# Narrow attention scores as plain fp32 products of two heads at once, with spare matmuls ahead of them, in a four-layer fp32 kernel

## The chip, the core and the metric

One core of a Trainium2 chip runs the whole program. The metric is device time in microseconds (us) of one execution; the kernel before is given by the median of three runs.

## What is computed

Four token sequences of 256 x 256 (batch 4, 256 tokens, width 256) pass through four layers, with a second input of 4 x 256 x 128 as context. All data are fp32. Layers 0 and 3 are gated attentions over the context (16 heads of 64) with a feed-forward net behind. Layer 2 mixes in a "memory" attention of one head. Layer 1, which the change touches, is, cut to its attentions:

```python
x = rms_norm(hidden_states, ln_in_w)
mixed = jnp.where(vm, x @ v_qkv, x @ l_qkv)
q, k, v = (heads(t, 16, 16) for t in jnp.split(mixed, 3, axis=-1))
q, k = apply_rotary(q, k, position_ids, l)
ctx = sdpa(q, k, v, causal=True)                  # 16 heads of 16
hidden_states = residual + jnp.where(vm, ctx @ v_dense, ctx @ l_dense)
ci = rms_norm(hidden_states, ln_post_cross_w)
cq = heads(ci @ cq_w, 16, 8)
ck, cv = (heads(t, 16, 8) for t in jnp.split(encoder_outputs @ ckv_w, 2, axis=-1))
cctx = sdpa(cq, ck, cv, causal=False)             # 16 heads of 8
hidden_states = hidden_states + cctx.reshape(b, l, CC) @ cdense_w
```

`sdpa` is the softmax of q k / sqrt(d), times v.

## The kernel before

A loop of two iterations (`ITERS`) each takes two sequences ("slots", `SLOTS`) through all layers. Every engine has its own program, written out at build time from one list of steps that `schedule()` makes: TensorE runs `matrix_order`, VectorE, ScalarE and GpSimd run the steps of theirs in `vector_order`. So each engine's order is fixed, and each waits on semaphores. Phases: 0 and 4 are the wide attentions ("x"), 1 is self attention, 2 is cross attention, 3 the memory attention; 5, 6 and 10 are the nets.

`attention()` goes through 32 items (2 slots x 16 heads). At step i it issues the scores of head i, the exponentials of head i-1, the transposes of the probabilities of head i-4 (`LAG_T`), and, after every fourth, the products with the values of four heads, 7 behind (`LAG_O`). In the text: S is a head's scores, T its transposes (three of 128 x 128 in self attention, where the upper triangle is left out, four in cross attention), V the values of four heads. S goes to four PSUM banks in turn (`RINGS`), T to three others, V to one.

- `wait_scores_bank` (L585): S of head n waits until head n-4 has left its bank. In self attention VectorE's masking (L1161, which also takes the row's extreme for the exponential and writes the scores to SBUF) frees the bank; in cross attention VectorE only takes the maximum (L1167), and the bank is free after ScalarE's exponential (L994).
- After every second V of self attention, and every fourth of cross attention, VectorE takes the reciprocal of the row sums and divides (L1206 to L1212). This stands in VectorE's queue ahead of the next head's masking.
- `paired_scores` (L593): in the wide attentions two heads are computed at once, in the upper and the lower half of the array's rows; the pair waits for both banks.
- Self scores (L627) are one product of 64 rows in a rounded fp32 type (fp32r): q and k are split into a rounded part and a rest, and stacked as four (`rotary`, L1234 to L1262). Per slot and half of the tokens, 16 transposes (`stackT`, `turn`, L751) bring them to the layout for scores, copied out by ScalarE as fp32r.
- Cross scores (L635) do the same with 32 rows; q is split by `qsplit` (L1288 to L1293), k by `ksplit`.

Before self attention TensorE goes through four pieces of `qk` and `v` products, with the `stackT` of the piece before behind each. Before cross attention stands a chain for two slots: `out` (L742, `w_dense`), norm on VectorE, `hT` (four transposes), ScalarE's copy with the gains, `cq`, `qsplit`, `stackT`.

Of the kernel before, what the change touches and what calls it, by code (L numbers as in the profile page):

```python
# [23 lines left out]
F32R = mybir.dt.float32r  # L24
# [6 lines left out]
P = 128  # L31
# [5 lines left out]
H = 16  # L37
# [22 lines left out]
def schedule():  # L60
# [37 lines left out]

    def norm(phase, s):
        step("stats", phase, s)  # L100
        step("norm", phase, s)

    def onward(last, last_phase, phase, filler=()):
# [10 lines left out]
        for f in filler:  # L114
            step(*f)
        step("hT", phase, 0)
# [36 lines left out]
    for n in range(len(tiles) + 1):  # L153
# [50 lines left out]
NO_BANK = {"stats", "norm", "rotary", "ksplit", "qsplit", "probs", "fuse", "out_rest", "ff2_rest"}  # L204
# [19 lines left out]
def fused_layers(  # L224
# [28 lines left out]
    for order in (matrix_order, vector_order):  # L253
        seen = {}
        for step in order:
            seen[step[0]] = seen.get(step[0], 0) + 1
            assert nth.setdefault(step, seen[step[0]]) == seen[step[0]]

    with ExitStack() as ctx:
# [53 lines left out]
        for s in range(SLOTS):  # L313
# [12 lines left out]
            qs.append(place(f"qs{s}", [P, 8, T], F32R, at=big))  # L326
            ks.append(place(f"ks{s}", [P, 8, T], F32R, at=big + 8 * KB))
            qc.append(place(f"qc{s}", [P, 4, T], F32R, at=big))
            kc.append(place(f"kc{s}", [P, 4, T], F32R))
# [20 lines left out]
        q_tmp = place("q_tmp", [P, 2, H, 4, SD], at=probsT_at)  # L350
        k_tmp = place("k_tmp", [P, 2, H, 2, 2, SD], at=probsT_at + 8 * KB)
        rot_a = place("rot_a", [P, 2, H, SD], at=probs_at)
        rot_b = place("rot_b", [P, 2, H, SD], at=probs_at + 2 * KB)
        kc_tmp = place("kc_tmp", [P, SLOTS, TT * H, 2, 2, CD], at=probsT_at + 8 * KB)

        qc_tmp = [place(f"qc_tmp{s}", [P, TT * H, 4, CD], at=slot_at[s] + 8 * KB) for s in range(SLOTS)]
        qc_raw = [place(f"qc_raw{s}", [P, TT * H, CD], at=slot_at[s] + 12 * KB) for s in range(SLOTS)]
# [121 lines left out]
        split_no = {step: n + 1 for n, step in enumerate(st for st in vector_order if st[0] in ("ksplit", "qsplit"))}  # L479
# [88 lines left out]
        def _(pe):  # L568
# [24 lines left out]
            def paired_scores(phase, s, hd):  # L593
# [4 lines left out]
                if hd % 4 == 0:  # L598

                    wait_drained(pe, ("qproj", phase, s, hd // 4))  # L600
                    wait_drained(pe, ("kproj", phase, s, hd // 4))
# [8 lines left out]
            def scores(phase, s, hd):  # L610
                kind = PHASES[phase]
                if kind == "x":
# [6 lines left out]
                if kind == "self":  # L619
                    if hd == 0:  # L620
                        for u in range(8):
                            wait_drained(pe, ("stackT", phase, s, u))
                    head = head_of(phase, hd)
                    j, r = head // 2, slice(64 * (head % 2), 64 * (head % 2) + 64)
                    for t in range(TT):
                        n = (t + 1) * P
                        last = mm(S[:, t, 0:n], qs[s][r, j, t * P:(t + 1) * P], ks[s][r, j, 0:n], start=True, stop=True)  # L627
                elif kind == "cross":
                    if hd == 0:
                        for u in range(2 * TT):  # L630
                            wait_drained(pe, ("stackT", phase, s, u))
                    head = head_of(phase, hd)
# [751 lines left out]
```

## Time and profile before

| what | us |
|---|---|
| median of 3 runs | 1055.39 (1053.78 to 1061.71) |
| span of the profiled execution | 1056.3 |
| TensorE busy with matmuls in it | 968.7 (92%) |
| VectorE busy | 523.5 (50%) |
| ScalarE busy | 503.1 (48%) |

The profiled execution stands in its span, 0.1% above the median. A busy TensorE is not TensorE at its peak: matmuls overlap, so the time from one start to the next counts, and the granted clock of a stretch (1.00 is 2.4 GHz, 0.50 is 1.2 GHz) says how fast the array ran. Times in the trace are from the start of the span.

### The profile page before, as it was taken

The numbers are of one execution on the slowest core, as the hardware profiler recorded it, in microseconds if no ns is written. First come the engines' busy times: TensorE is split into PE (matmuls) and PEld (weight loads), VectorE is DVE, ScalarE is ACT, GpSimd is POOL, SyncE is SP. The second block draws the span as 40 slices with busy tenths as digits, with TensorE's granted clock in tenths as the row PEclk, the third lists the DMA queues.
The fourth block names the chain that finished last, engine by engine and source line by source line (L and its number), as shares of the span: only waits on it lengthen the run. The fifth ranks groups of instructions, "written<-read, shape, count | busy, mean of one in ns | idle before, by whom it ended". The sixth has DMA issues, their size and how long they took to land.

```text
span 1056.3 us, 16567 instructions
## 1 busy us (share of the span) xinstructions
PE 968.7 (92%) x5840; PEld 722.4 (68%) x5840; DVE 523.5 (50%) x1861; ACT 503.1 (48%) x1310; POOL 37.3 (4%) x56
## 2 busy tenths in 40 slices
PE   4998999998989999899979989999889899898998
PEld 3765886566658776667856658766666687676676
DVE  2198246576554214594122963466755431148920
ACT  2597213664651024793335962157467210449921
POOL 3000100000000001000000010000000000010000
PEclk9999999697999999999989999998979999999999
DMA  7210313000000020000322003310000000200022
GB/s 238 99 54 2 113 35 133 1 2 1 1 1 1 1 80 1 1 1 2 120 65 81 2 1 120 113 48 2 2 1 2 2 1 0 80 1 1 2 75 75
DMA packets 25398, 41.14 MB, mean 39 GB/s; under 512 B 2496, under 2 KB 18960, under 8 KB 25312
## 3 DMA queue, kind: packets, MB, share of 16 engines
q1 hardware_dynamic: 22656, 33.25, 9.3%
q0 software_dynamic: 912, 3.51, 1.0%
q10 hardware_dynamic: 1744, 3.28, 0.9%
q8 instruction: 50, 0.82, 0.3%
q14 instruction: 36, 0.29, 0.1%
HBM read 38.98 MB, written 1.05 MB: 38 GB/s over the span
## 4 chain that ended last, share of the span: by engine, by line
PE 63%; DVE 23%; issue 7%; ACT 5%; ACTq 1%; POOL 1%; DMA 0%; SPq 0%; DVEq 0%; POOLq 0%
PE bank L726 33%; PE bank L742 10%; DVE masked L1161 8%; PE bank L664 6%; DVE probs L1189 5%; PE bank L715 3%; PE bank L635 3%; PE bank L751 3%; ACT probs L994 2%; PE bank L701 2%; DVE qT L1199 1%; DVE h L1206 1%; PE bank L709 1%; PE bank L627 1%; DVE rsum L1180 1%
## 5 line engine op out<-in xcount | busy, mean ns | idle before, releaser
L994 ACT ACTIVATE probs<-masked,negmax 128x256 f32<-128x256 f32 (+1 forms) x384 | 176.4, 483 | 28.6 <-DVE negmax L1161 28.5
L664 PE MATMUL bank<-ident,probs 128*128 128x128 f32 x976 | 166.7, 299 | 20.4 <-DVE probs L1189 14.5
L664 PEld LDWEIGHTS bank<-ident,probs 128*128 128x128 f32 x976 | 109.1, 147 | 74.4 <-issue 54.7
L902 ACT ACTIVATE probsT<-bank 128x512 f32<-128x512 f32 (+1 forms) x228 | 127.8, 566 | 49.2 <-PE bank L664 48.8
L1161 DVE CUSTOM_DVE_ANT_0 masked<-bank,media 128x256 f32<-128x256 f32 x256 | 97.2, 419 | 64.2 <-PE bank L605 64.2
L726 PE MATMUL bank<-hT,w_gu 128*128 128x256 f32 (+1 forms) x384 | 84.7, 381 | 3.5 <-DVE hT L1143 3.5
L1189 DVE TENSOR_SCALAR probs<-probs,rsum 128x256 f32<-128x256 f32 x256 | 80.9, 358 | 4.6
L726 PEld LDWEIGHTS bank<-hT,w_gu 128*128 128x128 f32 (+1 forms) x384 | 68.0, 179 | 19.1 <-DVE hT L1143 4.0
L605 PE MATMUL bank<-kT,qT 64*128 64x256 f32 x512 | 71.5, 399 | 5.2 <-DVE negmax L1161 4.2
L701 PE MATMUL bank<-probsT,v 128*64 128x256 f32 x512 | 65.4, 400 | 3.4 <-ACT probsT L902 3.4
L1167 DVE TENSOR_REDUCE negmax<-bank 128x2 f32<-128x512 f32 x68 | 45.8, 688 | 45.6 <-PE bank L635 38.1
L1229 DVE SCALAR_TENSOR_TENSOR x<-bank,gates,x 128x512 f32<-128x512 f32 x16 | 12.0, 751 | 113.0 <-PE bank L742 112.9
L726 PE MATMUL bank<-hT,w_q 128*128 128x256 f32 x256 | 57.2, 382 | 5.2 <-ACT hT L935 5.2
L605 PEld LDWEIGHTS bank<-kT,qT 64*128 64x128 f32 x512 | 47.1, 186 | 19.2 <-DVE negmax L1161 15.8
L935 ACT ACTIVATE hT<-bank,gains 128x256 f32<-128x256 f32 x40 | 19.6, 543 | 85.2 <-PE bank L751 85.2
L994 ACT ACTIVATE probs<-bank,negmax 128x256 f32<-128x256 f32 x136 | 56.1, 495 | 4.9 <-DVE negmax L1167 4.8
L726 PEld LDWEIGHTS bank<-hT,w_q 128*128 128x128 f32 x256 | 48.1, 190 | 14.0 <-ACT hT L935 7.8
L742 PE MATMUL bank<-w_o,qT 128*128 128x256 f32 x256 | 57.0, 381 | 0.0
L726 PE MATMUL bank<-hT,w 128*128 128x256 f32 x256 | 56.9, 379 | 0.0
L742 PE MATMUL bank<-w,g_act 128*128 128x256 f32 x256 | 56.2, 379 | 0.0
L742 PEld LDWEIGHTS bank<-w_o,qT 128*128 128x128 f32 x256 | 48.1, 190 | 7.6 <-issue 1.5
L1161 DVE CUSTOM_DVE_ANT_0 masked<-bank,causal 128x128 f32<-128x128 f32 (+1 forms) x128 | 40.2, 355 | 26.2 <-PE bank L627 16.3
(149 smaller groups left out, 1371.2 us busy)
## 6 DMA issues: line engine op xcount, KB each, us to landing
w<-L_W SPq DMA_DIRECT2D x8, 1024.0 KB, 6.5
w_kv<-L_Wkv SPq DMA_DIRECT2D x8, 512.0 KB, 4.7
w_q<-L_Wq SPq DMA_DIRECT2D x4, 1024.0 KB, 7.5
w_o<-L_Wo SPq DMA_DIRECT2D x4, 1024.0 KB, 9.9
w_gu<-L_v_gate SPq DMA_DIRECT2D x2, 688.0 KB, 4.3
w_gu<-L_l_gate SPq DMA_DIRECT2D x2, 688.0 KB, 5.7
w_gu<-L_v_up SPq DMA_DIRECT2D x2, 688.0 KB, 6.9
w_gu<-L_l_up SPq DMA_DIRECT2D x2, 688.0 KB, 8.1
```

The costliest lines, as they stand in the source:

```text
L605: last = mm(bank_of(key)[:, wide(t)], qT[s][r, hd // 2, tok(t)], kT[s][r, hd // 2, :], start=True, stop=True, tile_position=(XD * a, 0))
L635: last = mm(S[:, t, :], qc[s][r, j, t * P:(t + 1) * P], kc[s][r, j, :], start=True, stop=True, tile_position=(32 * (head % 4), 0))
L664: last = tr(PT[:, at:at + P], probs[:, n % PROBS, t, k * P:(k + 1) * P], ident[:, :])
L701: last = mm(O[XD * (a % 2):XD * (a % 2) + XD, T * (a // 2):T * (a // 2) + T], v[s][:, k, hd * XD:(hd + 1) * XD], pt[:, k * T:(k + 1) * T], ...
L715: last = mm(O[32 * a:32 * a + 32, at:at + T], columns, pt[:, k * T:(k + 1) * T], start=first and at == 0, stop=final and at == T, tile_pos ...
L726: last = mm(bank_of(key)[0:rows, cols], stationary, moving, start=(n == 0), stop=(n == len(terms) - 1))
L742: last = mm(bank_of(key)[:, wide(t)], tiles[:, k, tok(t)], weights, start=(n == 0), stop=(n == len(terms) - 1))
L902: return nc.scalar.activation(dst, src, ACT.Copy, scale=scale)
L994: last = nc.scalar.activation(probs[:, n % PROBS, t, 0:cols], scores, ACT.Exp, bias=negmax[:, n % SMALL, t:t + 1], scale=sign, **summed)
L1161: last = nc.vector.tensor_tensor_reduce(out=masked[:, n % MASKED, t, 0:cols], in0=bank_of(step)[:, t * T:t * T + cols], in1=mask, scale=1. ...
L1167: nc.vector.tensor_reduce(negmax[:, n % SMALL, :], bank_of(step)[:, :].rearrange("p (t k) -> p t k", t=TT), AX_X, ALU.max, negate=True).th ...
L1189: last = ts(p_t, p_t, rsum[:, n % SMALL, t:t + 1], None, ALU.mult)
```

## The change

- Self and cross scores go through `paired_scores`: plain fp32 operands, 16 (self) or 8 (cross) rows of a 32-row strip of the array, two heads in two strips at once. A pair's S stands at the even head.
- The splitting of q and k goes. `rotary` ends with one sum that writes q and k into `qk_tmp`, 32 columns a head; `stackT` has 8 transposes a piece in self attention in place of 16. `qsplit` is two products in place of three instructions, and `ksplit` two copies in place of four instructions.
- A step "busy" issues n matmuls of 256 columns in fp32 on `w_ckv` to bank 0, which nobody reads: 4 ahead of the last `stackT` and 3 ahead of self attention, 6, 2, 3 and 3 in the chain ahead of cross attention, 21 in an iteration.

```diff
+    def busy(phase, n):
+        matrix.append(("busy", phase, 0, n))
...
         for f in filler:
             step(*f)
+        if phase == 2:
+            busy(2, 6)
         step("hT", phase, 0)
...
-            run("stackT", 1, s, 4 * t + 4, 4 * t)
+            if n == len(tiles):
+                busy(1, 4)
+            run("stackT", 1, s, 2 * t + 2, 2 * t)
+    busy(1, 3)
     attention(1, H)
     onward("out", 1, 2)
+    busy(2, 2)
     step("cq", 2, 0)
     step("qsplit", 2, 0)
     step("hT", 2, 1)
+    busy(2, 3)
     step("cq", 2, 1)
     step("qsplit", 2, 1)
+    busy(2, 3)
...
                 for t in range(TT):
                     for a in range(2):
-                        key, r = ("scores", phase, s, hd + a), slice(XD * a, XD * a + XD)
-                        last = mm(bank_of(key)[:, wide(t)], qT[s][r, hd // 2, tok(t)], kT[s][r, hd // 2, :],
-                                  start=True, stop=True, tile_position=(XD * a, 0))
+                        key, n = ("scores", phase, s, hd + a), T
+                        if kind == "x":
+                            q, k, j, r, rows = qT[s], kT[s], hd // 2, XD * a, XD
+                        elif kind == "self":
+                            head, n = head_of(phase, hd + a), (t + 1) * P
+                            q, k, j, r, rows = qs[s], ks[s], head // 4, 32 * (head % 4), SD
+                        else:
+                            q, k, j, r, rows = qc[s], kc[s], (hd + a) // 4, 32 * ((hd + a) % 4), CD
+                        last = mm(bank_of(key)[:, t * T:t * T + n], q[r:r + rows, j, tok(t)], k[r:r + rows, j, 0:n],
+                                  start=True, stop=True, tile_position=(r, 0))
...
+                    elif kind == "busy":
+
+                        for _ in range(i):
+                            mm(bank[0][:, 0:T], w_ckv[:, 0:P], w_ckv[:, :], start=True, stop=True)
...
-                        then(tt(rot_a, rot_a, rot_b, ALU.add))
-
-                        q, k = rot_a[:, 0, :, :], rot_a[:, 1, :, :]
-                        q2 = q.unsqueeze(2).to_broadcast([P, H, 2, SD])
-                        copy(q_tmp[:, buf, :, 0:2, :].bitcast(F32R), q2)
-                        k2 = k.unsqueeze(2).to_broadcast([P, H, 2, SD])
-                        then(copy(k_tmp[:, buf, :, :, 0, :].bitcast(F32R), k2))
-                        tt(q_tmp[:, buf, :, 2:4, :], q2, q_tmp[:, buf, :, 0:2, :], ALU.subtract)
-                        tt(k_tmp[:, buf, :, :, 1, :], k2, k_tmp[:, buf, :, :, 0, :], ALU.subtract).then_inc(stack_ready, 1)
+                        tt(qk_tmp[:, buf, :, :, 0:SD], rot_a, rot_b, ALU.add).then_inc(stack_ready, 1)
...
-                        flat = bank_of(cq)[:, 0:TT * DC].rearrange("p (h d) -> p h d", d=CD)
-                        ins = ts(qc_raw[s][:, :, :], flat, float(CD) ** -0.5, None, ALU.mult)
-                        ins.then_inc(drained[unit[cq][0]], 1)
-                        wait_drained(dve, cq)
-                        q2 = qc_raw[s][:, :, :].unsqueeze(2).to_broadcast([P, TT * H, 2, CD])
-                        then(copy(qc_tmp[s][:, :, 0:2, :].bitcast(F32R), q2))
-                        tt(qc_tmp[s][:, :, 2:4, :], q2, qc_tmp[s][:, :, 0:2, :], ALU.subtract).then_inc(split_ready, 1)
+                        heads = bank_of(cq)[:, 0:TT * DC].rearrange("p (t a n d) -> p t n a d", t=TT, n=4, d=CD)
+                        for t in range(TT):
+                            last = ts(qc_tmp[s][:, t, :, :, 0:CD], heads[:, t], float(CD) ** -0.5, None, ALU.mult)
+                        last.then_inc(drained[unit[cq][0]], 1)
```

TensorE within self attention, first slot, right behind the first V, in the kernel before (L627 is S, its two token halves apart; L664 is T):

```order
L627 MATMUL bank<-ks_87,qs_86 128x128
L627 MATMUL bank<-ks_87,qs_86 128x256
L664 MATMUL bank<-ident,probs 128x128 x3
L627 MATMUL bank<-ks_87,qs_86 128x128
L627 MATMUL bank<-ks_87,qs_86 128x256
L664 MATMUL bank<-ident,probs 128x128 x3
```

The same place in the changed kernel, up to the next V (L628 is S, L667 is T, L712 is V):

```order
L667 MATMUL bank<-ident,probs 128x128 x3
L628 MATMUL bank<-ks_87,qs_86 128x128 x2
L628 MATMUL bank<-ks_87,qs_86 128x256 x2
L667 MATMUL bank<-ident,probs 128x128 x6
L628 MATMUL bank<-ks_87,qs_86 128x128 x2
L628 MATMUL bank<-ks_87,qs_86 128x256 x2
L667 MATMUL bank<-ident,probs 128x128 x3
L712 MATMUL bank<-probsT,vs_90 32x256
```

S of a head and T of another took turns; now S of two heads stand together, and the second pair stands ahead of the T and V that it used to follow in part.

TensorE ahead of cross attention in the kernel before (L742 is `out` of self attention, L751 transposes, L726 `cq`, L635 S):

```order
L742 MATMUL bank<-w_dense,hT_96 128x256 x8
L751 MATMUL bank<-ident,h_77 128x128 x4
L726 MATMUL bank<-w_cq,hT_78 128x128 x4
L751 MATMUL bank<-ident,h_95 128x128 x4
L726 MATMUL bank<-w_cq,hT_96 128x128 x4
L751 MATMUL bank<-ident,qc_tmp_127 128x128 x8
L751 MATMUL bank<-ident,qc_tmp_128 128x128 x8
L635 MATMUL bank<-kc_89,qc_88 128x256 x10
```

The same place in the changed kernel (L768 are the spare matmuls):

```order
L745 MATMUL bank<-w_dense,hT_96 128x256 x8
L768 MATMUL bank<-w_ckv 128x256 x6
L754 MATMUL bank<-ident,h_77 128x128 x4
L768 MATMUL bank<-w_ckv 128x256 x2
L729 MATMUL bank<-w_cq,hT_78 128x128 x4
L754 MATMUL bank<-ident,h_95 128x128 x4
L768 MATMUL bank<-w_ckv 128x256 x3
L729 MATMUL bank<-w_cq,hT_96 128x128 x4
L768 MATMUL bank<-w_ckv 128x256 x3
L754 MATMUL bank<-ident,qc_tmp_126 128x128 x8
L754 MATMUL bank<-ident,qc_tmp_127 128x128 x8
L628 MATMUL bank<-kc_89,qc_88 128x256 x12
```

The spare matmuls stand between the steps of the chain, and the first T of cross attention follows 12 matmuls of S instead of 10.

## Rows read from the trace of the kernel before

**Rows 1.** The page, granted clock of TensorE in 40 slices of 26.4 us.
```profile
PEclk9999999697999999999989999998979999999999
```
**Rows 2.** Stretches: from:to length, busy time (instructions) of each engine, granted clock, DMA.
```profile
189.80:206.90 17.10, 17.10 (x104) 10.48 (x103) 7.70 (x43) 10.94 (x30) 0.00 (x0) 0.50 0.01 2
...
251.90:254.70 2.80, 1.85 (x13) 1.50 (x13) 2.26 (x4) 2.30 (x7) 0.00 (x0) 1.00 0.00 0
254.70:268.40 13.70, 13.70 (x64) 8.90 (x66) 6.28 (x10) 9.58 (x24) 0.00 (x0) 0.50 0.00 1
...
712.10:722.30 10.20, 10.20 (x58) 6.38 (x57) 5.15 (x31) 6.96 (x20) 0.00 (x0) 0.50 0.01 3
...
773.50:787.20 13.70, 13.70 (x64) 8.96 (x68) 6.39 (x10) 9.69 (x24) 0.00 (x0) 0.50 0.01 1
...
49.30:62.70 13.40, 10.66 (x77) 7.41 (x76) 11.52 (x59) 11.15 (x39) 0.00 (x0) 1.00 0.48 158
247.90:251.30 3.40, 3.40 (x17) 3.00 (x17) 1.55 (x3) 1.20 (x2) 0.00 (x0) 0.50 0.00 0
```
**Rows 3.** Timeline of self attention: start, length, engine, line, names, shapes, count.
```profile
190.84 0.79 PE L627 MATMUL bank<-ks,qs 64*128 64x128 f32 x2
...
192.40 0.79 PE L627 MATMUL bank<-ks,qs 64*128 64x128 f32 x2
...
213.06 0.49 PE L627 MATMUL bank<-ks,qs 64*128 64x128 f32 x2
...
213.48 0.55 PE L664 MATMUL bank<-ident,probs 128*128 128x128 f32 x3
...
215.76 0.66 PE L709 MATMUL bank<-probsT,vs 128*32 128x256 f32 x8
...
217.23 0.49 PE L627 MATMUL bank<-ks,qs 64*128 64x128 f32 x2
...
217.38 1.76 DVE L1206 RECIPROCAL h<-bank 128x256 f32<-128x256 f32 x1
...
220.31 0.28 DVE L1161 CUSTOM_DVE_ANT_0 masked<-bank,causal 128x128 f32<-128x128 f32 x1
```
**Rows 4.** Timeline of cross attention.
```profile
261.35 0.83 ACT L994 ACTIVATE probs<-bank,negmax 128x256 f32<-128x256 f32 x2
...
272.04 0.50 PE L635 MATMUL bank<-kc,qc 32*128 32x256 f32 x2
...
273.05 0.66 PE L715 MATMUL bank<-probsT,vc 128*32 128x256 f32 x8
...
274.95 0.38 PE L635 MATMUL bank<-kc,qc 32*128 32x256 f32 x1
```
**Rows 5.** Timeline of a wide attention, TensorE.
```profile
71.58 1.14 PE L605 MATMUL bank<-kT,qT 64*128 64x256 f32 x8
72.64 1.09 PE L664 MATMUL bank<-ident,probs 128*128 128x128 f32 x8
```
**Rows 6.** Timeline ahead of self attention, TensorE.
```profile
179.54 1.04 PE L751 MATMUL bank<-ident,q_tmp 128*128 128x128 f32 x8
180.41 1.04 PE L751 MATMUL bank<-ident,k_tmp 128*128 128x128 f32 x8
...
184.17 1.72 PE L627 MATMUL bank<-ks,qs 64*128 64x128 f32 x10
```
**Rows 7.** Timeline ahead of cross attention, TensorE, first and second iteration.
```profile
234.83 7.17 PE L742 MATMUL bank<-w_dense,hT 128*128 128x256 f32 x32
...
761.86 0.66 PE L751 MATMUL bank<-ident,h 128*128 128x128 f32 x4 [0.21 <-DVE h L1133]
763.45 1.16 PE L726 MATMUL bank<-w_cq,hT 128*128 128x128 f32 x8 [0.93 <-ACT hT L935]
765.34 0.66 PE L751 MATMUL bank<-ident,h 128*128 128x128 f32 x4 [0.73 <-DVE h L1133]
...
770.82 1.21 PE L635 MATMUL bank<-kc,qc 32*128 32x256 f32 x8
```

More of the change, by code:

```diff
@@ L200, in schedule @@
     return matrix, vector
-NO_BANK = {"stats", "norm", "rotary", "ksplit", "qsplit", "probs", "fuse", "out_rest", "ff2_rest"}
+NO_BANK = {"busy", "stats", "norm", "rotary", "ksplit", "qsplit", "probs", "fuse", "out_rest", "ff2_rest"}
 def head_of(phase, i):
@@ L255, in fused_layers @@
         for step in order:
+            if step[0] == "busy":
+                continue
             seen[step[0]] = seen.get(step[0], 0) + 1
@@ L476, in readers_no @@
             return nth[("values", phase, s, i // min(4, heads_of(phase)))]
-        split_no = {step: n + 1 for n, step in enumerate(st for st in vector_order if st[0] in ("ksplit", "qsplit"))}
+        split_no = {step: n + 1 for n, step in enumerate(st for st in vector_order if st[0] == "ksplit")}
         root_no = {step: n + 1 for n, step in enumerate(st for st in vector_order if st[0] in ("stats", "fuse"))}
@@ L597, in paired_scores @@
                     wait_scores_bank(head_no(phase, s, hd + a))
[L598 to L601 removed]
+                kind = PHASES[phase]
+                if kind == "x":
+                    if hd % 4 == 0:
+                        wait_drained(pe, ("qproj", phase, s, hd // 4))
+                        wait_drained(pe, ("kproj", phase, s, hd // 4))
+                elif hd == 0:
+                    for u in range(2 * TT):
+                        wait_drained(pe, ("stackT", phase, s, u))
                 for t in range(TT):
                     for a in range(2):
[L604 to L606 removed]
+                        key, n = ("scores", phase, s, hd + a), T
+                        if kind == "x":
+                            q, k, j, r, rows = qT[s], kT[s], hd // 2, XD * a, XD
[6 more added lines that the diff above has]
+                                  start=True, stop=True, tile_position=(r, 0))
                         if t == TT - 1:
@@ L610, in scores @@
             def scores(phase, s, hd):
-                kind = PHASES[phase]
-                if kind == "x":
+                if PHASES[phase] != "mem":
                     if hd % 2 == 0:
@@ L618, in scores @@
                 S = bank_of(key)[:, :].rearrange("p (t k) -> p t k", t=TT)
[L619 to L632, printed above, removed]
-                    j, r = head // 4, slice(32 * (head % 4), 32 * (head % 4) + 32)
-                    for t in range(TT):
-                        last = mm(S[:, t, :], qc[s][r, j, t * P:(t + 1) * P], kc[s][r, j, :], start=True, stop=True,
-                                  tile_position=(32 * (head % 4), 0))
-                else:
-                    wait_drained(pe, ("hT", 3, s, 0))
-                    wait_drained(pe, ("mem", 3, s, 0))
-                    for t in range(TT):
-                        for k in range(KD):
-                            last = mm(S[:, t, :], hT[s][:, 0, k, t * P:(t + 1) * P], kmem[s][:, k, :],
-                                      start=(k == 0), stop=(k == KD - 1))
+                wait_drained(pe, ("hT", 3, s, 0))
+                wait_drained(pe, ("mem", 3, s, 0))
+                for t in range(TT):
+                    for k in range(KD):
+                        last = mm(S[:, t, :], hT[s][:, 0, k, t * P:(t + 1) * P], kmem[s][:, k, :],
+                                  start=(k == 0), stop=(k == KD - 1))
                 last.then_inc(filled[unit[key][0]], 1)
@@ L1267, in _ @@
                         for t in range(TT):
-                            k2 = both[:, t, 0, :, :].unsqueeze(2).to_broadcast([P, H, 2, CD])
-                            last = copy(kc_tmp[:, s, H * t:H * t + H, :, 0, :].bitcast(F32R), k2)
-                        then(last)
-                        for t in range(TT):
-                            k2 = both[:, t, 0, :, :].unsqueeze(2).to_broadcast([P, H, 2, CD])
-                            last = tt(kc_tmp[:, s, H * t:H * t + H, :, 1, :], k2,
-                                      kc_tmp[:, s, H * t:H * t + H, :, 0, :], ALU.subtract)
+                            last = copy(kc_tmp[:, s, t, :, :, 0:CD], both[:, t, 0, :, :].rearrange("p (a n) d -> p n a d", n=4))
                         last.then_inc(split_ready, 1)
```

44 lines of the change are left out of this document (20 added, 24 removed).

## The prediction

> **What bounds the kernel now.** I read the page first: TensorE is busy in 92% of the span, so most stages end with it, and its granted clock is 1.00 nearly everywhere. The slices below 9 are the 8th, 10th, 28th and 30th, the self and cross attentions of both iterations, and the 21st, where the second iteration begins [rows 1]. The stretches give their lengths: 17.1 and 10.2 us at 0.50 in self attention, 13.7 and 13.7 in cross attention, TensorE busy throughout [rows 2]. The reader is to see there that 54.7 us run at 1.2 GHz with TensorE as the last to be waited for. A wide attention, which does fp32 scores of pairs and the same transposes, keeps 1.00 in its first 13.4 us although TensorE is busy in only 10.7 of them [rows 2].
>
> The timeline gives the price of a head. In self attention at half clock S to S is 1.56 us (190.84 to 192.40); at full clock three heads take 2.70, so 0.90 a head: S 0.42, T 0.48. V of four heads takes 1.47 (215.76 to 217.23) [rows 3]. Half clock thus wastes 0.66 of 1.56, 42%. I use 43% for V's sake, as V is denser. Four heads take 4 x 0.90 + 1.47 = 5.07. In cross attention S and T take 1.01 together (272.04 to 273.05) and V 1.90, so four heads take 5.94 [rows 4]; T has one transpose more than in self attention, 0.59, which leaves 0.42 for S.
>
> VectorE is close behind in self attention. After every second V it divides for 2.93 us (217.38 to 220.31) before it masks the next head [rows 3].
>
> **The change part by part.**
>
> *The clock.* If it stays at 2.4 GHz, 43% of 54.7 us come back: -23.5. What fills the stretches after the change is fp32 S of pairs, as in the wide attention that keeps the clock [rows 2], and it is preceded by the spare matmuls. No row shows pairs of 16 or 8 active rows; the bounds are 0 and -23.5, and I take the nearest row, the wide attention, so -23.5.
>
> The row that speaks on transposes: from 247.9 to 251.3 TensorE did `cq` and then transposes at 0.50, and from 251.9 it was back at 1.00 [rows 2]. The Trainium skill, "TensorE: Matmul & The Clock Gate", Part 4, says that transposes don't count as activity for the clock in the way matmuls do. By that rule the T between the pairs would not help to hold the clock, and the sum would go to the last rival below; the trace bears it out only in part, since here the clock rose right behind transposes.
>
> *A pair of scores.* No row shows a pair in 32-row strips. The nearest is the wide attention: a pair's 8 instructions (two halves of the tokens, two heads, and each fp32 product is recorded as two) take 1.06 us until T begins [rows 5]. Cross attention has the same columns: 1.06. In self attention the first token half has 128 columns: 32 matmuls of 256 columns take 7.17, 0.22 each, and 8 of 128 take 1.16, some 0.12 each without the last one's tail [rows 7], so two steps of 0.10 go: 0.86. From below, four steps of 0.22 can't be beaten: 0.88 and 0.68. From above, the whole 1.14 and 0.94. With 32 pairs of each kind in both iterations these bounds move the sum by -11.5 to +5.
>
> *Self attention in steady state.* T costs 0.11 a transpose (0.87 for 8 [rows 6]), so six in a row cost 0.81. Four heads: 2 x 0.86 + 0.81 + 2 x 0.48 + 1.47 = 4.96 against 5.07, nothing much. But the pair waits for the head of three before, not four. Behind the second V stand T, pair, six T, pair; the last pair needs the masking of the head that VectorE does after its division. That masking ends 0.7 after 220.31, 3.8 behind V's end [rows 3], and TensorE hears of it at 3.9. It has work for 0.48 + 0.86 + 0.81 = 2.15. It then waits 1.7, with two T and a V queued behind the waiting pair. The eight heads between two divisions take 3.9 + 3 x 0.86 + 2.25 (T) + 2.94 (two V) = 11.65 against 10.14. Each iteration has two such divisions with pairs still to come: +3.0, +6.0 in all. In the kernel before, single S ran ahead by one more head and nothing waited.
>
> *Cross attention.* Four heads: 2 x 1.06 + T 1.03 for eight + 2 x 0.59 + V 1.90 = 6.23 against 5.94, +0.3; five such rounds after the first V: +1.4. Before the first V: six pairs (6.4) against eleven S (4.7) +1.7, T in eights -0.4, and the third pair waits for the second head's exponential, not the first's (0.83 [rows 4], part of it covered): +0.6; so +1.9. Once an iteration the division (1.76 and a product of 0.4) stands ahead of a maximum (0.7) that a pair waits for by way of its exponential (0.83): 3.8 behind V, for which TensorE has work for 0.59 + 1.06 + 1.03 = 2.7. Of the 1.1 I take 0.7, as single scores wait for exponentials at times too. Sum +4.0 an iteration, +8.0.
>
> *Ahead of self attention.* Eight transposes less in each of three pieces, which TensorE does without a wait: 3 x 0.87 = -2.6. From the last but one `stackT` to the first S it takes 4.63 now (179.54 to 184.17 [rows 6]): 16 T, a wait for the splitting on VectorE, 16 T. Without two of the three eights already counted, it becomes 0.87 + 4 spare (1.75) + 0.87 + 3 spare (1.3) + 0.1 = 4.9 in place of 4.63 - 0.87 = 3.76: +1.1. Sum -1.5, -3.0 in all. VectorE's four instructions less and ScalarE's copies less lie beside TensorE, except behind the last piece, where the spare matmuls fill the time.
>
> *Ahead of cross attention.* In the second iteration 9.2 us pass from the end of `out` (0.21 before 761.86) to the first S at 770.82 [rows 7]. After it: 6 spare 2.6, all on the path, since `hT` was ready after 0.2; `cq` follows `hT` by 1.59 as now, at 4.2, with 2 spare hidden in that wait of 0.93; `hT` of the second slot at 5.15, no longer waiting (its input came at 3.7); 3 spare reach to 7.0, 0.3 past ScalarE; `cq` to 8.0; 3 spare to 9.3; 16 T and ScalarE's copies to 11.2. So +2.0, though `qsplit` is shorter. In the first iteration part of the 3.4 us at half clock [rows 2] comes back too: between 0 and 1.5, I take 0.7. Together +3.3. All 21 spare matmuls are 42 instructions x 0.215 = 9.0 us an iteration; the two chains grow by 1.1 and 2.0, so the rest fills waits or the place of transposes and splitting that go. Without that cover it would be 9.0.
>
> Sum: -23.5 + 6.0 + 8.0 - 3.0 + 3.3 = -9.2 on a span of 1056.3; on the median of 1055.4 that is 1046.2.
>
> **The rivals.**
>
> *No wait behind the divisions.* If pairs cost their lower bound or VectorE's masking is in time, the +6.0 goes, and some of +8.0: about -17, 1038. For it: pairs halve the changes between S and T. Against: VectorE's order is fixed, and its 2.93 are in the rows [rows 3].
>
> *The clock falls in cross attention alone.* There the first two pairs end at 2.1 us and the third waits till about 3.7; only 8 rows are active. Then 43% of 27.4 us return, +11.8: 1058, no change that shows.
>
> *The clock is not held in either (the slow side).* If matmuls of few rows, or S between transposes, don't hold it, the same stretches run at 0.50: +23.5, less the 3 us of waits for VectorE that a slow TensorE hides in the first rounds. -9.2 + 20.5 = +11: 1067. The kernel pays for spare matmuls and pairs and gets nothing. It decides from 21 us at half clock in the four stretches (9.2 / 0.43), where the gain is used up. Against it: the wide attention's 1.00 [rows 2].
>
> **How the numbers follow.** Forecast 0.60, no waits 0.15, cross alone 0.13, not held 0.12. A measurement here can tell about 1%, 10.5 us, from no change. The forecast is only 1.3 us from that line, so with its own spread of some 5 us (1041 to 1051) I put 0.25 of its 0.60 beyond it: faster 0.25 + 0.15 = 0.40; within 0.35 + 0.13 = 0.48; slower 0.12. The range reaches to the pair's lower bound (1034) and past the clock falling in cross attention, 1061.
>
> **What would show it.** Right: 1.00 in all four stretches; S to T 0.86 and 1.06; a wait of 1.5 to 2 us on the masking before the second pair behind a division; self attention about 46 us in the first iteration (50.7 now, 184.17 to 234.83 [rows 6, 7], less 43% of 17.1, plus 3.0); the first cross S 11 us after `out`. Wrong: stretches at 0.50; a pair above 1.2; no wait of TensorE on VectorE. More than 21 us at half clock make the forecast wrong in sign.

## The result, and the profile after

The changed kernel takes 1089.14 us (median of 4 runs, 1083.5 to 1096.7), the kernel before 1058.55 in the same session: a ratio of 1.0299, 95% interval 1.0239 to 1.036. The forecast was 1046.2 with a range of 1034 to 1061, so the sign was wrong. The profiled execution's span is 1088.7 us, 32.4 more than that of before. Among the later runs one (1685.55 us) and one of the kernel before (1832.05 us) fell in a slow state and are left out of the medians below.

The granted clock on the page of the changed kernel (40 slices of 27.2 us; it answers to [rows 1]):

```profile
PEclk9999999698899999999989999988969999999999
```

In the attentions of layer 1 the kernel before read 6 and 7 in the first iteration and 8 and 7 in the second; now it is 6, 8, 8 and 8, 8, 6. The clock was to come back there; it fell further. Stretches of the kernel before, by stage: from the start of `qk` to the first S of self attention, self attention, from `out` to the first S of cross attention, cross attention, and self attention of the second iteration (columns as in [rows 2]):

```profile
154.86:184.17 29.31, 28.48 (x132) 19.43 (x133) 20.57 (x45) 9.15 (x23) 0.69 (x1) 1.00 0.41 145
184.17:234.83 50.66, 47.44 (x418) 31.08 (x417) 32.45 (x148) 34.79 (x91) 0.00 (x0) 0.83 0.01 2
234.83:251.91 17.08, 14.28 (x75) 11.87 (x73) 11.11 (x28) 3.21 (x7) 1.38 (x2) 0.90 0.00 0
251.91:306.50 54.59, 52.80 (x449) 34.99 (x448) 28.40 (x42) 37.38 (x90) 0.00 (x0) 0.87 0.01 2
706.81:754.48 47.67, 44.44 (x418) 29.58 (x417) 32.34 (x148) 34.49 (x91) 0.00 (x0) 0.89 0.01 2
```

The same five stages of the changed kernel, and three stretches at half clock:

```profile
155.29:183.09 27.80, 27.80 (x115) 18.43 (x115) 12.51 (x29) 6.62 (x17) 0.69 (x1) 1.00 0.43 153
183.09:239.71 56.62, 50.33 (x481) 32.48 (x481) 32.31 (x148) 34.14 (x89) 0.00 (x0) 0.79 0.01 2
239.71:257.62 17.91, 17.85 (x103) 15.68 (x101) 9.09 (x26) 2.91 (x7) 1.38 (x2) 1.00 0.00 1
257.62:320.28 62.66, 58.26 (x514) 37.95 (x513) 27.74 (x42) 38.48 (x90) 0.00 (x0) 0.84 0.01 1
721.87:775.57 53.70, 47.39 (x481) 30.67 (x480) 32.23 (x148) 34.11 (x89) 0.00 (x0) 0.84 0.01 2
...
186.70:207.20 20.50, 20.50 (x131) 12.79 (x133) 8.68 (x49) 12.65 (x34) 0.00 (x0) 0.50 0.01 2
224.30:227.70 3.40, 3.40 (x36) 1.96 (x35) 1.44 (x10) 2.15 (x7) 0.00 (x0) 0.50 0.00 0
...
289.10:292.50 3.40, 3.40 (x32) 1.75 (x35) 1.22 (x2) 2.00 (x5) 0.00 (x0) 0.50 0.00 0
```

Read the length first, then the clock (the column of 0.50 to 1.00). Self attention grew by 6.0 us in either iteration, cross attention by 8.1 in either (62.65 against 54.58 in the second); together +28.1 of the 32.4. The way to self attention became 1.5 us shorter, the way to cross attention 0.8 and 1.6 longer. The long falls at the starts are still there: 20.5 us in place of 17.1 at the start of self, 17.1 in place of 13.7 in cross. New are short ones in mid-attention, of 3.4 us each: at 224.3 in self, at 289.1 in cross, and three in the second iteration (two in self, one in cross). In the four attentions 81.9 us run at 0.50 after the change, 54.7 before.

### The profile page after: what moved, and what is told of

Read it like the earlier page. It is cut to its first block, busy times and chain, and to the rows that moved or that the text cites. A ratio compares the mean times of both kernels' runs of the same rounds, so it can differ in the third digit from the quotient of the medians.

```text
span 1088.7 us, 17113 instructions
## 1 busy us (share of the span) xinstructions
PE 996.7 (92%) x6116; PEld 738.9 (68%) x6116; DVE 497.4 (46%) x1817; ACT 499.0 (46%) x1294; POOL 37.5 (3%) x56
## 4 chain that ended last, share of the span: by engine, by line
PE 68%; DVE 20%; issue 6%; ACT 3%; ACTq 1%; DMA 1%; POOL 0%; SPq 0%; POOLq 0%; DVEq 0%
PE bank L729 32%; PE bank L745 10%; DVE masked L1164 8%; PE bank L667 6%; PE bank L628 6%; DVE probs L1192 5%; PE bank L718 3%; PE bank L712 3%; PE bank L754 3%; PE bank L704 2%; DVE h L1209 2%; PE bank L768 2%; DVE qT L1202 1%; DVE rsum L1183 1%; ACT probs L997 1%
## 5 line engine op out<-in xcount | busy, mean ns | idle before, releaser
L667 PE MATMUL bank<-ident,probs 128*128 128x128 f32 x976 | 162.6, 302 | 17.6 <-DVE probs L1192 14.5
L667 PEld LDWEIGHTS bank<-ident,probs 128*128 128x128 f32 x976 | 112.9, 150 | 87.3 <-issue 79.0
L628 PE MATMUL bank<-kT,qT 64*128 64x256 f32 x512 | 71.5, 398 | 5.2 <-DVE negmax L1164 4.2
L704 PE MATMUL bank<-probsT,v 128*64 128x256 f32 x512 | 67.8, 411 | 3.4 <-ACT probsT L905 3.4
L628 PEld LDWEIGHTS bank<-kT,qT 64*128 64x128 f32 x512 | 47.0, 186 | 19.2 <-DVE negmax L1164 15.8
L704 PEld LDWEIGHTS bank<-probsT,v 128*64 128x64 f32 x512 | 37.1, 146 | 25.0 <-issue 9.2
## 6 DMA issues: line engine op xcount, KB each, us to landing
w_o<-L_Wo SPq DMA_DIRECT2D x4, 1024.0 KB, 10.3
```

The lines of the kernel that those rows point to most:

```text
L628: last = mm(bank_of(key)[:, t * T:t * T + n], q[r:r + rows, j, tok(t)], k[r:r + rows, j, 0:n], start=True, stop=True, tile_position=(r, 0))
L667: last = tr(PT[:, at:at + P], probs[:, n % PROBS, t, k * P:(k + 1) * P], ident[:, :])
L704: last = mm(O[XD * (a % 2):XD * (a % 2) + XD, T * (a // 2):T * (a // 2) + T], v[s][:, k, hd * XD:(hd + 1) * XD], pt[:, k * T:(k + 1) * T], ...
```

## The wait behind a division, and the pairs

TensorE in self attention of the changed kernel, behind a second V:

```profile
208.77 0.87 PE L667 MATMUL bank<-ident,probs 128*128 128x128 f32 x6
211.33 0.92 PE L628 MATMUL bank<-ks,qs 16*128 16x128 f32 x8 [1.69 <-DVE negmax L1164]
...
214.62 0.92 PE L628 MATMUL bank<-ks,qs 16*128 16x128 f32 x8
215.47 0.87 PE L667 MATMUL bank<-ident,probs 128*128 128x128 f32 x6
...
222.94 0.92 PE L628 MATMUL bank<-ks,qs 16*128 16x128 f32 x8 [1.66 <-DVE negmax L1164]
```

VectorE in the same place:

```profile
207.62 1.76 DVE L1209 RECIPROCAL h<-bank 128x256 f32<-128x256 f32 x1 [2.84 <-PE bank L712]
209.42 0.42 DVE L1211 TENSOR_TENSOR h<-bank,h 128x256 f32<-128x256 f32 x1
209.88 0.76 DVE L1213 TENSOR_TENSOR hT<-h,expert 128x256 f32<-128x256 f32 x2
```

The second pair waits 1.69 us for the masking that stands behind the division, as forecast (1.7), twice an iteration (211.33 and 222.94). A pair takes 0.85 (214.62 to 215.47), as forecast (0.86). Cross attention, its first three pairs, one pair later, and the pair behind its division:

```profile
257.62 1.26 PE L628 MATMUL bank<-kc,qc 8*128 8x256 f32 x16
261.20 1.53 PE L628 MATMUL bank<-kc,qc 8*128 8x256 f32 x8 [2.32 <-ACT probs L997]
...
281.65 1.13 PE L628 MATMUL bank<-kc,qc 8*128 8x256 f32 x8
282.71 0.66 PE L667 MATMUL bank<-ident,probs 128*128 128x128 f32 x4
...
303.22 1.13 PE L628 MATMUL bank<-kc,qc 8*128 8x256 f32 x8 [1.24 <-ACT probs L997]
```

The third pair starts 3.6 us after the first (forecast: 3.7), and a pair takes 1.06 (forecast: 1.06). The pair behind the division waits 1.24 us, where 0.7 was taken. So the parts that were worked out from durations hold, but for this wait. What remains is the clock.

The short falls do not all stand in the same relation to the waits. The three in self attention (224.3, 746.5 and 760.2) begin within 1.5 us of the end of a wait behind a division. The two in cross attention (289.1 and 825.0) begin 14 us ahead of the one wait behind a division there (303.22), with TensorE busy for 20 us before them.

## The experiments

Two theories of the falls. A: matmuls with few active rows (rows of the 128-row array that a matmul uses), and transposes, don't hold TensorE's clock, however busy it is. B: TensorE's waits let it fall, at the start of an attention and behind the divisions. Each run is compared with the kernel before on the same chip, which took 1053.8 to 1056.1 there. To find what a profile has at half clock from a stage row, take 2 x (1 - clock) x length.

**32 rows in place of 16 and 8** (the columns beside q and k zeroed by GpSimd):

```diff
-                            q, k, j, r, rows = qs[s], ks[s], head // 4, 32 * (head % 4), SD
+                            q, k, j, r, rows = qs[s], ks[s], head // 4, 32 * (head % 4), 32
...
+                            for tile in (kc_tmp, qk_tmp, qc_tmp[0], qc_tmp[1]):
+                                nc.gpsimd.memset(tile, 0.0).then_inc(tmp_zeroed, 1)
```

> The changed kernel, with each narrow score product over the whole 32 rows of its strip (the rows beyond 16 or 8 are zeros, written by GpSimd while it has nothing else to do). Same instructions, columns and waits. Theory A (few active rows: a product of 16 or 8 rows doesn't hold TensorE's clock): with 64 of 128 rows in use by a pair, half clock in the self and cross attentions and the chains ahead of them falls from 82 us to under 40, and the time to about 1070 or below. Theory B (TensorE's waits at the start and behind divisions let the clock fall): no change, about 82 us at half clock and 1089.

Measured: 1088.3, ratio 1.026 (1.0194 to 1.0326). By the total nothing moved, and neither of the two outcomes came: two things cancel. About 54.6 us of the attentions are at half clock instead of 81.9, and the mid-cross falls are gone. Self attention of the two iterations:

```profile
189.86:243.31 53.45, 47.19 (x481) 30.79 (x481) 32.22 (x148) 34.02 (x89) 0.00 (x0) 0.84 0.01 2
728.99:776.46 47.47, 41.16 (x482) 27.52 (x481) 32.39 (x148) 33.23 (x89) 0.00 (x0) 0.96 0.01 2
```

In the first the start falls for 13.7 us (from 193.5); in the second, with the same matmuls in the same order and the same wait of 0.72 us ahead of the third pair, it does not fall. Yet the first net became 7 us longer per iteration, because of where the zeroing stands: VectorE's norm in this run, then in the changed kernel:

```profile
125.49 5.70 DVE L1143 TENSOR_SCALAR h<-x,mv,rstd 128x256 f32<-128x256 f32 x2 [0.80 <-POOL rstd L1042]
```

```profile
125.73 0.73 DVE L1138 TENSOR_SCALAR h<-x,mv,rstd 128x256 f32<-128x256 f32 x2 [0.81 <-POOL rstd L1041]
```

GpSimd's four fills (125.40 to 130.7) ran beside it. The run points to the rows and leaves open how much they do; the late division with 32 rows below repeats it without this stall.

**No spare matmuls:**

```diff
     def busy(phase, n):
-        matrix.append(("busy", phase, 0, n))
+        pass
```

> The changed kernel without the 21 spare matmuls. If they hold no clock: half clock stays near 82 us, and only their part on the path goes, 1.1 + 2.0 and somewhat more per iteration, about -6 to -8, some 1082. If they hold some of it: half clock grows, and the time stays or rises.

Measured: 1091.01, ratio 1.0315 (1.0259 to 1.0371). The way to self attention falls to 24.8 us and that to cross to 15.3 and 17.9, but some 100 us of the attentions are at half clock. The 21 matmuls just pay for themselves; they are neither the loss nor a gain.

**The old scores with the spare matmuls:**

```diff
+            if n == len(tiles):
+                busy(1, 4)
             run("stackT", 1, s, 4 * t + 4, 4 * t)
+    busy(1, 3)
     attention(1, H)
```

> The kernel before with only the 21 spare matmuls added at the same places. Theory B (waits ahead of the attentions let the clock fall): the falls at the starts go, about 50 of 58 us at half clock, and the time goes to about 1058 + 8 - 20 = 1046. Theory A (the scores themselves don't hold it): the falls stay, and the time rises by the spare matmuls on the path, about +8, 1066.

(The 14 of the chain ahead of cross attention stand where the change has them.) Measured: 1057.61, ratio 1.0005 (0.9977 to 1.0032). The starts fall all the same, 10.2 and 13.7 us in the first iteration, 10.2 and 10.2 in the second: 44 us in place of 54.7, and the matmuls cost what that gives. The falls stay, as theory A has it, though the time is under the 1066 that went with it. With the run before this one it puts the loss on the new scores and their order.

**The division one head later in VectorE's order**, so that the masking goes ahead of it:

```diff
                 step("scores", *items[i])
+            vector.extend(held)
+            held = []
...
-                step("values", phase, s, h // batch)
+                if phase in (1, 2):
+                    matrix.append(("values", phase, s, h // batch))
+                    held.append(("values", phase, s, h // batch))
+                else:
+                    step("values", phase, s, h // batch)
```

> The changed kernel with VectorE's division one head later in its order, in self and cross attention, so that the masking that the second pair waits for comes first. If the wait of 1.7 us costs what the prediction says: six such waits go (two in self, one in cross, per iteration), about -6 to -8 at unchanged half clock, some 1082. Theory B also expects the falls of the clock in mid-attention to go, another -1.5 each, some 1076. If the wait is only moved: no change.

Measured: 1064.85, ratio 1.0079 (1.0048 to 1.0111), 24 us under the changed kernel and lower than either expectation (1082, 1076). Self and cross attention of the first iteration, and the two stretches at half clock in them:

```profile
180.03:227.48 47.45, 44.07 (x481) 29.14 (x480) 32.20 (x148) 33.25 (x89) 0.00 (x0) 0.89 0.01 2
245.40:305.13 59.73, 56.67 (x513) 37.66 (x512) 27.66 (x42) 38.29 (x90) 0.00 (x0) 0.86 0.01 1
...
184.50:194.70 10.20, 10.20 (x65) 6.38 (x66) 5.74 (x34) 7.46 (x20) 0.00 (x0) 0.50 0.01 2
249.30:266.40 17.10, 17.10 (x88) 11.17 (x88) 6.54 (x10) 9.09 (x22) 0.00 (x0) 0.50 0.01 1
```

No fall in mid-attention is left; those at the starts stay (54.6 us in all). The first self attention is 9.2 us shorter. Its clock column gives 2 x 0.21 x 56.62 = 23.8 us at half clock in the changed kernel and 2 x 0.11 x 47.45 = 10.4 here, and 43% of the difference is 5.8; the other 3.4 are the two waits of 1.7. Not all of the 5.8 comes of the division, though. Of the 13.4 us, 10.2 lie in the fall at the start, which in the changed kernel is over at 207.2, ahead of its first division at 207.62; and the changed kernel's own second iteration has a start of 10.2 us, as here. Behind a wait stand only the 3.4 us at 224.3, and two such falls in the second iteration. The two mid-cross falls are gone as well, but they did not stand behind a wait. So the waits' length is shown by this run; that they take the clock along is tested further below, by filling them.

**The same edit on the kernel before:**

> The kernel before, with VectorE's divisions one head later, as a control. If the waits behind divisions exist only with pairs (in the kernel before, single scores run ahead by one head), the time is that of before within 0.5%. If the old scores lose time behind divisions as well, it is 3 to 6 us less, and the gain of the late division on the changed kernel overstates what the change itself brought.

Measured: 1064.09, ratio 1.0073 (1.0037 to 1.0109), slower; neither of the two outcomes. So the gain just seen belongs to the pairs. Single scores don't wait behind a division, and a later one lets the next V wait for its bank (0.5 us at two of them, 2.0 us in place of 1.1 at the last but one V of self attention). That makes some 2 us in the first iteration; the profile also has 7 us more at half clock in the second self attention and 3.4 more ahead of the first cross attention, and whether these come of the edit isn't shown.

**Late division, and matmuls of no use within the attentions' starts**, ahead of the third to sixth pair, 128 active rows, into the bank of V before its first use:

```diff
+FILL = {1: {4: (0, 3), 6: (0, 2), 8: (0, 2), 10: (0, 2)}, 2: {4: (0, 5), 6: (0, 2), 8: (0, 2), 10: (0, 2)}}
...
+                    elif kind == "fill":
+                        wait_free(pe, ("O", phase, 0, 0))
+                        for _ in range(i):
+                            mm(bank[7][:, 0:T], w_ckv[:, 0:P], w_ckv[:, :], start=True, stop=True)
```

> The changed kernel with VectorE's divisions one head later, and 9 (self) and 11 (cross) matmuls of no use more in the first ten heads of each attention, of 128 active rows: 3 and 5 in the wait ahead of the third pair, 2 ahead of each of the next three pairs. The late division alone took 1064.9 and left 10.2 us at half clock at the start of self and 17.1 at the start of cross, per iteration. Theory A (matmuls of few active rows and transposes don't hold the clock, products with the values and other matmuls of all rows do): the starts stay at 1.00, self gets 4.4 back and pays 3.1, cross gets 7.3 back and pays 2.5, so -6 per iteration, some 1053. Theory B (only TensorE's waits count): the long wait ahead of the third pair is filled, so the clock holds too, 1053, but then the twin run with 16 active rows gives the same. If neither, the starts stay at 0.50 and the matmuls cost 0.43 us each or more: 1064.9 + 17 = 1082.

**The twin with 16 active rows:**

```diff
-                            mm(bank[7][:, 0:T], w_ckv[:, 0:P], w_ckv[:, :], start=True, stop=True)
+                            mm(bank[7][:, 0:T], w_ckv[0:16, 0:P], w_ckv[0:16, :], start=True, stop=True, tile_position=(0, 0))
```

> The same, at the same places and in the same number, but each of the matmuls of no use has 16 active rows in place of 128. They take the array the same time. Theory A (active rows count): the clock falls at the starts as without them, 10.2 and 17.1 us or more at 0.50, and the matmuls cost 0.43 to 0.9 us each: 1075 to 1085. Theory B (waits count): the starts stay at 1.00, as in the twin run, some 1053.

Measured: 1053.74 with 128 rows (0.9972, 0.9941 to 1.0002), 1076.12 with 16 (1.0192, 1.015 to 1.0235). Self attention, cross attention, and the start of self attention, with 128 rows:

```profile
181.27:227.19 45.92, 43.32 (x499) 29.42 (x498) 32.08 (x148) 33.14 (x89) 0.00 (x0) 1.00 0.01 2
245.11:299.48 54.37, 53.53 (x535) 36.69 (x534) 27.52 (x42) 38.23 (x90) 0.00 (x0) 1.00 0.01 2
...
181.27:194.65 13.38, 13.38 (x120) 9.42 (x120) 8.31 (x50) 10.78 (x28) 0.00 (x0) 1.00 0.01 2
```

and with 16:

```profile
183.05:240.07 57.02, 54.39 (x500) 36.50 (x499) 32.19 (x148) 33.42 (x89) 0.00 (x0) 0.76 0.01 2
257.98:320.17 62.19, 61.09 (x536) 41.20 (x535) 27.63 (x42) 38.21 (x90) 0.00 (x0) 0.84 0.00 1
...
183.05:204.00 20.95, 20.95 (x131) 14.99 (x130) 8.42 (x50) 11.91 (x31) 0.00 (x0) 0.59 0.01 2
```

These are the runs that decide on the starts. At the start of self attention TensorE is busy without a break in both (13.38 of 13.38 us, 20.95 of 20.95); with 128 rows the clock stays at 1.00, with 16 it is 0.59 in the mean. Same places, same count, same columns: the active rows tell them apart, and filling the waits with narrow matmuls did not help. It is no chance of one execution: the mean clock of the whole program is 0.987 to 0.993 in the ten runs with 128 rows and 0.954 to 0.965 in the six with 16. For the starts, theory A holds. With 128 rows no start falls, but the second iteration still has 9.5 us at half clock: 6.1 at the end of self attention, behind a wait of 1.75 us for the last division, and 3.4 in mid-cross. (One thing in the expectation was off: matmuls of 16 rows lie in part beside S in another strip, so they cost the array less time than those of 128.)

**The same filling in the changed kernel with its own division order, without and with matmuls in the waits behind the divisions**, 4, 4 and 3 of them, written to the bank that the waiting pair is about to fill:

```diff
+BEHIND = {(1, 1, 2): 4, (1, 1, 10): 4, (2, 1, 10): 3}
...
                 for a in range(2):
                     wait_scores_bank(head_no(phase, s, hd + a))
+                    if a == 0:
+                        for _ in range(BEHIND.get((phase, s, hd), 0)):
+                            mm(bank_of(("scores", phase, s, hd))[:, 0:T], w_ckv[:, 0:P], w_ckv[:, :], start=True, stop=True)
```

> The changed kernel with the matmuls of no use of 128 active rows in the first ten heads of each attention (9 in self, 11 in cross), VectorE's divisions where the change has them. The starts stood at 0.50 for 20.5, 17.1, 10.2 and 17.1 us: 43% of 64.9 comes back, -27.9; the matmuls cost 3.1 and 2.5 us more than the waits they fill, +11.2. Theory A with the waits behind divisions as a cause of their own for the falls in mid-attention: these stay (17 us at 0.50 in five places): 1089 - 17 = 1072. If the falls in mid-attention only followed from slow starts, they go too: 1065. If the time comes to the 1054 of the run with late divisions, the divisions were no cause at all.

> The same, and 4, 4 and 3 matmuls of no use of 128 rows in the waits that remain behind the divisions (ahead of the pairs of heads 2 and 10 of the second slot in self, 10 in cross; written to the bank that the pair is about to fill). The waits themselves of 1.7, 1.7 and 1.2 us stay. Theory A: the clock falls there because few rows are active while the array waits, so with the waits filled it holds, and the time is 4 to 7 us under the run without them. If only the wait's own length counts, nothing changes, or it is up to 2 us more.

Measured: 1070.84 without (1.0137, 1.0061 to 1.0212), 1060.95 with (1.0044, 1.0016 to 1.0072). Without: self attention of both iterations, and the pair behind the division:

```profile
181.79:232.33 50.54, 45.02 (x500) 30.46 (x499) 32.07 (x148) 33.81 (x89) 0.00 (x0) 0.97 0.01 2
...
706.24:762.78 56.54, 51.00 (x499) 33.49 (x499) 32.16 (x148) 34.10 (x89) 0.00 (x0) 0.85 0.01 2
```

```profile
217.13 0.92 PE L635 MATMUL bank<-ks,qs 16*128 16x128 f32 x8 [1.65 <-DVE negmax L1175]
```

With them:

```profile
182.30:231.29 48.99, 46.78 (x515) 32.28 (x515) 32.08 (x148) 33.76 (x89) 0.00 (x0) 1.00 0.01 2
...
703.55:752.54 48.99, 46.78 (x515) 32.27 (x514) 32.08 (x148) 33.77 (x89) 0.00 (x0) 1.00 0.01 2
```

```profile
214.27 1.89 PE L622 MATMUL bank<-w_ckv 128*128 128x256 f32 x8
216.10 0.92 PE L641 MATMUL bank<-ks,qs 16*128 16x128 f32 x8
```

The pair comes no earlier against the T before it (from the T's start 2.54 us against 2.52), so the wait is as long as it was; but the clock stays up, and 10 us go, more than the 4 to 7 expected, since in that profile 30.7 us of the attentions were still at half clock and 3.4 with the waits filled. So TensorE's waits and the active rows both bear on the falls in mid-attention: with matmuls of all rows in the waits, and the same narrow ones around them, none of the six falls comes, and one other of 3.4 us, in cross attention and behind no wait, does. In the late-division run, where these waits are gone, no fall stands there either. (Filling with narrow matmuls was not tried here.) What this run still has over the late division with the same filling, 7.2 us, is near the waits' own length (four of 1.7 and two of 1.2 make 9).

**Late division with 32 rows**, the two tiles zeroed right behind the last V of the wide attention, where VectorE is idle:

```diff
                         nc.gpsimd.memset(vs[s][:, :, :, :], 0.0).then_inc(vs_zeroed, 1)
+                        if s == 1:
+                            for tile in (kc_tmp, qk_tmp):
+                                nc.gpsimd.memset(tile, 0.0).then_inc(tmp_zeroed, 1)
```

> The changed kernel with late divisions, no matmuls within the attentions, and 32 active rows a head in place of 16 and 8 (64 in a pair): the columns beside q and k are zeroed by GpSimd where VectorE has nothing to do, so that the 7 us per iteration of the first 32-row run do not come. If 64 active rows are enough to hold the clock, the 54.6 us at 0.50 of the late-division run go: 1064.9 - 23.5 = 1041. If they help in part, half as much, 1053. If rows below 128 all count as few, or if it is the waits at the starts that count, the time is that of the late-division run within 0.5%, 1060 to 1069.

Measured: 1054.9, ratio 1.0 (0.997 to 1.0031); help in part. Self and cross attention, and the third pair of each:

```profile
180.75:225.17 44.42, 41.06 (x481) 27.30 (x480) 32.36 (x148) 32.57 (x89) 0.00 (x0) 0.96 0.01 2
243.09:302.82 59.73, 56.58 (x513) 37.69 (x512) 27.64 (x42) 38.21 (x90) 0.00 (x0) 0.86 0.01 1
```

```profile
183.05 0.92 PE L637 MATMUL bank<-ks,qs 32*128 32x128 f32 x8 [0.72 <-DVE negmax L1176]
...
246.66 2.01 PE L637 MATMUL bank<-kc,qc 32*128 32x256 f32 x8 [2.31 <-ACT probs L1006]
```

With the same wait of 0.72 us that the late-division run has at this place, both starts of self attention now hold the clock, with 64 active rows in a pair; with 32 both fell. But in the first 32-row run one of the two starts fell with 64 rows, the same matmuls and the same wait, so 64 rows held it in three starts of four. At the start of cross attention, where TensorE waits 2.31 us, 64 rows never held it, and 17.1 us fall as before.

**The old scores with the filling**, 9 and 8 matmuls, then 6 and 5 (one ahead of heads 6, 8 and 10 in place of two):

```diff
+FILL = {1: {4: (1, 3), 6: (0, 2), 8: (0, 2), 10: (0, 2)}, 2: {4: (0, 2), 6: (0, 2), 8: (0, 2), 10: (0, 2)}}
...
-FILL = {1: {4: (1, 3), 6: (0, 2), 8: (0, 2), 10: (0, 2)}, 2: {4: (0, 2), 6: (0, 2), 8: (0, 2), 10: (0, 2)}}
+FILL = {1: {4: (1, 3), 6: (0, 1), 8: (0, 1), 10: (0, 1)}, 2: {4: (0, 2), 6: (0, 1), 8: (0, 1), 10: (0, 1)}}
```

> The kernel before with 9 (self) and 8 (cross) matmuls of no use, 128 active rows, within the first ten heads of each attention. Theory A: the clock holds at the starts: 43% of 17.1, 10.2 and twice 13.7 us come back (-23.5), and the matmuls cost 2.5 us more than the waits that they fill at each start (+10): some 1042, faster than both kernels. Theory B (waits alone): the one wait at each start (1.4 and 0.95 us) is filled and the clock holds as well: 1042. If the clock falls anyway: +4 to +8 per start, 1075 to 1085.

> The kernel before with half of the matmuls of no use ahead of heads 6, 8 and 10: one each in place of two, the 3 and 2 in the first waits as they were. Where the clock still holds, 3 x 0.43 us go at each of four starts: 1042.3 - 5 = 1037. For each start at which it falls, 4 to 7 us come back: 1045 to 1055 if it falls at two or more.

Measured: 1042.33 (0.9885, 0.9833 to 0.9938) and 1039.28 (0.9822, 0.9767 to 0.9878). The second, self and cross attention:

```profile
184.11:228.66 44.55, 42.72 (x429) 28.94 (x429) 32.32 (x148) 34.28 (x91) 0.00 (x0) 1.00 0.01 2
245.73:295.73 50.00, 49.16 (x460) 32.98 (x459) 28.30 (x42) 37.03 (x90) 0.00 (x0) 1.00 0.01 2
```

This beats both kernels: 1.8% under the one before by the ratio, 14.6 us by the medians, with its scores untouched. The clock was worth what the prediction said (-23.5, less what the matmuls cost); the place to buy it was another. In the old kernel too S has fewer than 128 active rows, 64 or 32, and up to the first V only transposes stand between; rows and waits were not parted on the old scores themselves, since this filling does both.

## Why the prediction was wrong

Its terms against the two profiled executions:

| term | forecast | measured |
|---|---|---|
| clock in the four attentions | -23.5 | +11.7 |
| self attention, waits and pairs | +6.0 | +6.2 |
| cross attention, waits and pairs | +8.0 | +10.3 |
| ahead of self attention | -3.0 | -3.0 |
| ahead of cross attention | +3.3 | +2.4 |
| elsewhere | 0 | +4.8 |
| sum | -9.2 | +32.4 |

Measured for the clock is 43% of 27.2 (81.9 less 54.7); what is left of 12.0 and 16.1 are the two terms below it. The last term is two stretches of 3.4 us at half clock in the wide attention of layer 3, 1.6 us each, and 1.2 and 0.4 us at places ahead of layer 1; the runs with 1070.84 and 1060.95 don't show the first two, so they are not put down to the change. Cross attention is 2.3 over its forecast; 1.1 of that is its wait behind the division, twice 1.24 us where 0.7 was taken.

*The step that failed* is "No row shows pairs of 16 or 8 active rows; the bounds are 0 and -23.5, and I take the nearest row, the wide attention, so -23.5." Two faults are in it. The wide attention looked near by its order of instructions, but it was the farthest in what counts: its pairs have 128 active rows [rows 5]. The row that was near in this was the old self attention itself: 64 active rows in S, busy throughout, at 0.50 [rows 2, 3]. That the active rows decide at the starts is shown by the twin runs with 128 and 16 rows. And the upper bound of 0 took the old falls as the worst case, though the change halves the active rows, from 64 to the 32 of a pair in self attention and from 32 to 16 in cross: the clock could fall more, and did (81.9 us in place of 54.7).

*The waits behind the divisions* were found, placed and sized rightly, 1.7 us [rows 3], but priced by their length alone. Filled with matmuls of 128 rows, at the same length, they gave back 10 us.

*The rule set aside.* The Trainium skill, "TensorE: Matmul & The Clock Gate", Part 4, says that transposes don't count toward the clock as matmuls do. The rival that follows from it had 0.12, because `cq` and transposes had been followed by full clock [rows 2]. The runs here fit what the Trainium skill says there: with S of few rows and T alone the clock stayed at 0.50 until the first V was under way (249.30 to 266.40 in the late-division run), and with matmuls of 128 rows between them at 1.00. None of them parts T from S of few rows, so how much of it is the transposes isn't shown. The row that was held against the rule had `cq` in it, which is 128 rows wide.

*The rivals.* The slow side, "not held in either", had the right mechanism and came to 1067. It fell short by 22: it kept the old stretches (54.7 us at 0.50) where there were to be 81.9 (11.7 us), and hid 3 us of waits that were not hidden; the rest is cross attention and the 4.8 elsewhere. Its point of decision, 21 us at half clock, held.

*What was right:* the pair's price, the wait behind the division, the third cross pair's start, the first cross S 10.7 us behind `out`'s end (11 forecast), the way to self attention. At full clock the self attention of the changed kernel with a late division takes 45.9 us with 9 matmuls in it (some 3 us more) and without the two waits (3.4 less), so the forecast of 46 for it was fair too, had the clock come.

*Left open:* why 64 active rows mostly hold the clock at the start of self attention and not in cross (a longer wait, 2.31 against 0.72 us, and more transposes together; nothing was run that parts the two); why 64 rows fell in one start of self attention and in the old scores, and held in three starts; and what the two falls in mid-cross of the changed kernel come of, which stand behind no wait. Plain fp32 scores of single heads were not tried either.

## What to carry to other kernels

Before a change is credited with clock, count the active rows of what will fill the stretch, not TensorE's busy share: 20.95 us of 20.95 busy ran at 0.59 here. Where a row-tiled or narrow matmul must stay, a few full-row matmuls in the waits that are there anyway, up to the first product that is itself 128 rows wide, cost 0.43 us each and gave 15 us net. And a wait of a microsecond between narrow matmuls is to be priced with the clock that it can take along, here about its own length again (10 us for waits of 9).

## What was not expected of the hardware

- The active rows decided over the clock at the same busy share (1.00 against 0.59). With the 64 rows of two 32-row strips the outcome was mixed: three starts of self attention held it, one fell, in the same order with the same wait.
- Half clock costs less than half: a self attention head takes 1.56 in place of 0.90 us [rows 3], 42%; in the run with 1070.84 the second self attention took 56.54 with 17.0 us at half clock and, with the waits filled, 48.99 with none, 44%.
- GpSimd filling SBUF tiles stretched two of VectorE's operations from 0.73 to 5.70 us together, about the length of the fills. The Trainium skill, "SBUF — State Buffer", in "SBUF: two separate sides", says that VectorE, in a mode that uses two ports, and GpSimd share a pair of ports, which the one that starts first holds for its whole instruction while the other is blocked. The trace fits, with 5.70 us beside fills from 125.40 to 130.7, but no row shows in which mode VectorE's operations ran.
